# Eight constant bf16 matmuls per scan unit beside the sums, outside the left half's convolutions

### Which function is being tuned?

```python
delta = softplus(einsum('bkrl,kdr->bkdl', dts, dt_proj_w) + dt_proj_b)
A = -exp(A_logs)
def step(h, t):                       # h: (B, 4 directions, 192 channels, 16 states)
    u_t, d_t, b_t, c_t = t
    h = exp(d_t[..., None] * A) * h + (d_t * u_t)[..., None] * b_t[:, :, None, :]
    return (h, einsum('bkdn,bkn->bkd', h, c_t))
_, ys = lax.scan(step, h0, scan_in)   # 4096 positions
ys = ys + Ds * xs4                    # then the four directions are summed, normalised,
                                      # gated with silu(z) and projected
```

### Which lines change?

PY's bank has 512 columns, of which the sums use the first 256. The change names the other half IDLE. In each unit's slot, ahead of the partner's matmuls and of the wait for GpSimd's product, TensorE makes eight matmuls with a constant 128x128 bf16 weight matrix over 256 columns of the same constant tile into IDLE. They depend on nothing that changes, and nobody reads the result. Slots 176 to 309, in which the convolutions are merged, get none; some 250 of the 384 units do.

```diff
--- before.py
+++ after.py
@@ -543,7 +543,7 @@
         self.PA = [sb("PA", [128, 256])[:, :], RA[:, 3 * PADN - 256:3 * PADN]]
         self.PU = ps("PU", [128, 2, 1024])
         PY = ps("PY", [128, 512])
-        self.PY = PY[:, 0:256]
+        self.PY, self.IDLE = PY[:, 0:256], PY[:, 256:512]
         self.PB = [ps(f"PB{i}", [128, 512]) for i in range(NP)]
         self.PB += [self.PU[:, i // 2, (i % 2) * 512:(i % 2) * 512 + 512] for i in range(4)]
         self.PB.append(PY)
@@ -1066,6 +1066,9 @@
                 g, v = w % 4, w // 4
                 if v and g == 0:
                     pe.wait_ge(S["s_y"], v)
+                if not 176 <= u < 310:
+                    for n in range(8):
+                        mm(K.IDLE, K.SELB[:, 0:128], K.SELB[:, 128:384], g == n == 0, True)
                 if v in PARTNERS and g == 0:
                     s_partner(w)
                 pe.wait_ge(S["s_mulC"], w + 1)
```

### What does the profiler show before the change?

The page is one execution under the profiler, slowest core; times in us unless marked ns, Lnnn a source line. Parts: engine busy times, 40 slices in busy tenths (PEclk is TensorE's granted clock), DMA queues, the critical chain, the costliest instruction groups (busy, mean ns, idle before and its releaser), DMA issues.

```text
span 2207.0 us, 28919 instructions; the slowest of 8 cores (2182.0 to 2207.0 us)
## 1 busy us (share of the span) xinstructions
PE 1736.7 (79%) x9553; PEld 712.8 (32%) x9644; DVE 1668.9 (76%) x1351; ACT 1202.3 (54%) x2028; POOL 1484.9 (67%) x766
## 2 busy tenths in 40 slices
PE   5996999999999858677678676647778778775666
PEld 2553777744443312222122121102222222222222
DVE  3884465512453479898888989989999999999994
ACT  3663444344647557777666768544545544545542
POOL 2564677600000158897887888988898898989983
PEclk9997999999999868688777677668989898878988
DMA  2313322201111465765746567576476479577552
GB/s 65 74 53 84 95 78 78 61 22 29 50 42 40 92 179 152 194 176 149 204 124 174 155 160 178 153 168 155 114 170 157 126 183 191 137 166 185 124 134 66
DMA packets 139710, 272.39 MB, mean 123 GB/s; under 512 B 30022, under 2 KB 71090, under 8 KB 139564
## 3 DMA queue, kind: packets, MB, share of 16 engines
q1 hardware_dynamic: 139564, 270.54, 48.4%
HBM read 203.60 MB, written 66.85 MB: 123 GB/s over the span
## 4 chain that ended last, share of the span: by engine, by line
PE 39%; issue 20%; DVE 20%; DMA 9%; ACT 7%; POOL 5%; SPq 1%; DVEq 0%; ACTq 0%; POOLq 0%
PE PB L735 19%; PE PU L735 15%; DVE SC L1773 9%; DVE PU L1548 8%; DMA SC<-dld 6%; PE PY L735 4%; ACT PU L1135 2%; DVE T L1551 2%; POOL SC L1928 2%; ACT SC L1135 1%; SPq L1975 1%; ACT RA L1135 1%; DVE RA L1548 1%; DMA RA<-x1d 1%; ACT T L1135 1%
## 5 line engine op out<-in xcount | busy, mean ns | idle before, releaser
L1928 POOL TENSOR_TENSOR SC<-SC,BRS 128x1024 f32<-128x1024 f32 x384 | 900.9, 2359 | 213.8 <-DVE SC L1773 122.7
L1773 DVE TENSOR_TENSOR_SCAN SC<-SC,CR,PU 128x1024 f32<-128x1024 f32 x245 | 575.0, 2347 | 46.9 <-ACT SC L1135 16.1
L735 PE MATMUL PU<-PTS,SELB 128*128 128x512 bf16 x569 | 222.7, 467 | 353.0 <-DVE SC L1773 336.8
L1135 ACT ACTIVATE SC<-SC,A 128x1024 f32<-128x1024 f32 x329 | 376.5, 1147 | 139.3 <-DMA SC<-dld 137.2
L1548 DVE TENSOR_TENSOR PU<-PU,BRS 128x1024 f32<-128x1024 f32 x329 | 398.0, 1210 | 36.2 <-PE PU L735 35.8
L735 PE MATMUL PY<-SC,CB 128*32 128x256 f32 x3072 | 293.6, 466 | 5.8 <-ACT YS L1135 4.7
L735 PEld LDWEIGHTS PU<-PTS,SELB 128*128 128x128 bf16 x658 | 52.7, 103 | 546.2 <-issue 539.0
L1773 DVE TENSOR_TENSOR_SCAN SC<-SC,PU 128x1024 f32<-128x1024 f32 x84 | 192.1, 2286 | 26.0 <-ACT SC L1135 15.7
L1893 POOL TENSOR_TENSOR RB<-RB,BRS 96x504 f32<-96x504 f32 x12 | 15.0, 1251 | 254.0 <-ACT BRS L1135 253.8
L735 PE MATMUL PB<-RA,PX 96*128 96x512 f32 x288 | 166.3, 667 | 1.7 <-ACT SC L1135 1.7
L735 PEld LDWEIGHTS PY<-SC,CB 128*32 128x32 f32 x3072 | 72.4, 120 | 238.2 <-issue 188.6
(11 more groups left out here) (291 smaller groups left out, 3036.0 us busy)
## 6 DMA issues: line engine op xcount, KB each, us to landing
SC<-dld SPq DMA_DIRECT2D x192, 512.0 KB, 5.7
BRS<-bcd SPq DMA_DIRECT2D x64, 512.0 KB, 9.6
PTS<-ptd SPq DMA_DIRECT2D x288, 64.0 KB, 4.3
ptd<-RA SPq DMA_DIRECT2D x22, 576.0 KB, 6.6
yd<-YS SPq DMA_DIRECT2D x96, 128.0 KB, 3.9
tkd<-RB SPq DMA_DIRECT2D x32, 230.0 KB, 3.9
RA<-tkd SPq DMA_DIRECT2D x32, 230.0 KB, 2.6
RA<-tkd SPq DMA_DIRECT2D x64, 115.0 KB, 2.7
```

The lines of the kernel that those rows point to most:

```text
L735: return nc.tensor.matmul(out, w, x, start=start, stop=stop, skip_group_check=True)
L1135: return ac.activation(out, in_, f, **kw)
L1773: v.tensor_tensor_scan(h, a, x, 0.0 if first else K.CR[:, gi:gi + 1], MUL, ADD).then_inc(S["s_scan"], 1)
L1928: po.tensor_tensor(K.HC[:, w % NHC, :], K.H[:, w % NH, :], K.BR[:, (w // 24) % NBR, 1, w % 2, :], MUL).then_inc(S["s_mulC"], 1)
```

### How fast was the old version?

| What | Value |
|---|---|
| Median of 3 runs | 2208.98 us (2205.69 to 2251.32) |
| Profiled execution, time | 2208.73 us |
| Its span on the slowest core | 2207.0 us |
| Spans of the 8 cores | 2182.0 to 2207.0 us |
| TensorE (PE) matmuls busy | 1736.7 us, 79% |
| VectorE (DVE) busy | 1668.9 us, 76% |
| ScalarE (ACT) busy | 1202.3 us, 54% |
| GpSimd (POOL) busy | 1484.9 us, 67% |

### What did the forecast say?

VectorE was taken to set the pace, its idle 21 of 200 us (1200 to 1400 us) bounding the gain. From 2209 us, plus 10 lost in bursts, minus 22 gained, came 2197 us, range 2165 to 2226 us.

### What happened to the run time?

Change in run time: +2.0%.

| | before | after |
|---|---|---|
| Median of all runs (4 each) | 2229.3 us | 2283.08 us |
| Lowest | 2205.69 us | 2247.79 us |
| Profiled execution, time | 2208.73 us | 2253.84 us |
| Slowest core of that execution | 2207.0 us | 2252.1 us |

The ratio of after to before is 1.0197, with a 95% interval of 1.013 to 1.0264: about 43 us slower. Both medians include disturbed runs, which the ratio leaves out.

The account below looks back on a forecast made before the run.

Parts of the forecast that it names:

- VectorE sets the pace and TensorE has bursts that end last: Where preparation is merged in: VectorE busy 179.00 of 200 us from 1200 us, TensorE about 70%, sometimes finishing last.
- The clock rises: From 1200 to 1400 us, TensorE's granted clock was to go from 0.74 to the convolution stretch's 0.86.
- Cost of a batch, 0.86 us at the upper level: Per unit on TensorE, 2048 columns equal four expansions: 0.86 us, or 1.9 us at the low clock level.
- Nearly all hidden under waits for scans: Over roughly 250 units, 215 us of added TensorE time was to fall almost wholly within its waits for scans.
- 10 us lost in the bursts: Inside TensorE's bursts, filler is served before work VectorE waits for; 10 us counted as lost.
- Gain 22 us from the clock: 14 us from VectorE's 27.6 us of expansion waits, 8 us from waits of GpSimd, ScalarE and the final stretch.
- ScalarE's queue as a second path: From 800 to 1400 us, VectorE's 20.8 us of decay waits: the decays' queue partly hangs on TensorE's bursts.
- The way to end slower: Clock stays or TensorE's queue fills: filler costs 1.9 us in each of the first 160 units, adding some 25 us.

### Why was the prediction wrong?

The main cause: the eight matmuls add 0.87 us per unit to TensorE's in-order queue, and while the preparation of later units is merged in, that time lands in front of work that other engines wait for. It costs about 30 of the 43 us. With the filler left out of units 0 to 157 alone, the ratio to the kernel before fell from 1.0197 to 1.006. The rest is mostly in the last 74 units and the final chain, 5.1 and 5.7 us.

- **The forecast** was 2197 us, a gain of 12 us in a range of 2165 to 2226 us; the profiled execution took 2253.84 us. The direction was wrong.
- **VectorE sets the pace and TensorE has bursts that end last.** Right. VectorE was waiting for expansions and for decays for 27.6 and 20.8 us from 800 to 1400 us, and those waits were what moved: to 38.8 and 34.9 us.
- **The clock rises.** Right, and by more than forecast: 0.75 to 0.94 from 800 to 1400 us, where 0.86 was assumed.
- **Cost of a batch, 0.86 us at the upper level.** Right: from the start of an expansion to the sums behind it TensorE took 0.53 us before and takes 1.40 us with a batch between them, 0.87 us more.
- **"Nearly all hidden under waits for scans", 10 us lost in the bursts.** This is the step that failed. 158 batches add 137 us, about as much as the 132.1 us that TensorE waited for scans in the 600 us from 800 to 1400 us. And that slack isn't where the batches are: they come in every unit, also in those in which TensorE is behind. Four matmuls per unit (0.44 us added) made the stretch from scan 0 to 158 longer by 6 us, eight by 30 us and twelve by 51 us. With thirty matmuls of 16 columns per unit (0.75 us added, clock 0.80) it lost 35 us. Without any pay-back from the clock the change would thus have cost about 41 us in this stretch, 15 us in the last units and, with the 5.7 us of the final chain, some 60 us in all, an estimate, where 10 us had been counted for the whole kernel.
- **Gain 22 us from the clock.** About the right size: some 11 us in the preparation stretch and 10 us in the last units, estimated by scaling the loss with the thirty narrow matmuls, at a clock of 0.80 and 0.84, to the queue time of the eight wide ones. The scaling is in proportion, which the losses above are not, so it is rough. TensorE's own work shrank, but the batches took more than that back: from scan 0 to scan 158 it was busy 524.9 us instead of 444.4 us, mean over the cores.
- **ScalarE's queue as a second path.** Named only in passing. It mattered as much as the direct one: VectorE's waits for decays grew by 14.1 us, those for expansions by 11.2 us. ScalarE's waits for TensorE at its copies of preparation results (into RA, PX and T) grew from 73.0 us (39.5 + 18.7 + 14.8) to 91.3 us (45.2 + 25.6 + 20.5), and the decays stand behind those copies.
- **The way to end slower** was named, with 2234 us, under the condition that the clock does not rise or the queue fills. The second half came true with the clock up, and its 25 us for the first 160 units is near the 29.8 us measured there. It left out the last units and the final chain.
- **The final chain** was not looked at. The last sums start 11.1 us after the start of the last scan instead of 5.5 us, and the time from the last scan's start to the end grew from 38.0 to 43.8 us.

What fell as an explanation: with the filler moved behind the sums in three units of four, the ratio stayed at 1.0218, so its place ahead of the sums is not the main cause. With thirty matmuls of 16 columns, a quarter of the columns and hardly a higher clock, the ratio was 1.0245, so neither the columns nor the higher clock are it. What stays open: 3.5 us between scans 158 and 310. The kernel without filler in the preparation does not show them (503.6 us against 504.8 before), and those with other fillers took 504.4 to 506.5 us there, so it may be no more than a difference between executions.

### What carries over to other kernels?

Filler on an engine with an in-order queue is only free in time that the engine would have idled at that very place, so compare the batch with the idle time of the units in which the engine is behind, not with the sum of its waits over a stretch: here 0.44 us more in the queue per unit cost 6 us and 0.87 us cost 30 us. Set the clock's pay-back against it as a term of its own, sized on what ends last: in the stretch of the preparation a rise from 0.75 to 0.94 gave back about 11 us, while the filler behind it cost about 41 us, both estimates. And look at the chain at the end, where nothing hides a batch.

### What did the hardware show beyond that?

- Matmuls of 16 columns behind one another, all with the same 128x128 bf16 weights, started every 25 ns (thirty and the step to the sums took 0.83 us, twelve 0.38 us: 0.45 us for eighteen), each with a weight load on record of mostly 95 to 98 ns. So a load's recorded length says nothing of what it takes in the queue here. The Trainium skill, "TensorE: Matmul & The Clock Gate", section "Back-to-back issue gap", gives a floor of about 25 ns for the spacing at 1 to 64 columns; these runs agree.
- Matmuls of 256 columns with their loads started every 109 ns at the upper level (twelve and the step to the sums took 1.41 us, eight 0.97 us: 0.44 us for four). The same section of the Trainium skill gives 109 ns by its formula for an isolated matmul (256 / 2.4 + 2.5) and warns that at few columns the formula leaves out the loads; here the trace agrees with it.
- At nearly the same busy time the granted clock differed: from 800 to 1400 us TensorE was busy 467.35 us at 0.79 with twelve matmuls of 16 columns per unit, and 464.70 us at 0.88 with four of 256 columns:

```profile
800.00:1400.00 600.00, 467.35 (x3760) 192.55 (x3760) 527.09 (x305) 416.56 (x696) 492.03 (x209) 0.79 0.62 167
```

```profile
800.00:1400.00 600.00, 464.70 (x2544) 180.43 (x2542) 523.18 (x303) 409.17 (x686) 492.71 (x209) 0.88 0.63 167
```
